# One root and one reciprocal per batch in two layer norms, and the cross attention's value product in two halves

## The chip, the cores and the metric

The kernel runs on one core of a Trainium2 chip. The metric is the device time of one execution in microseconds (us). The kernel before takes 4859.56 us, the median of three runs (4856.39 to 4865.3). Its profiled execution took 4851.99 us, 4850.3 us of it from the first to the last instruction. What this kernel's measurement can tell from no change is about 0.2%.

The engines of a core are TensorE (PE; its weight loads, PEld, are listed apart), VectorE (DVE), ScalarE (ACT), GpSimd (POOL) and SyncE (SP, which here only starts transfers). Each runs its own list of instructions in order, and they wait for each other by semaphores. Matrix products land in PSUM (8 banks of 512 float32 columns on 128 partitions); everything else is in SBUF.

## The reference

An encoder and decoder layer with relative position biases (8 batches, 1444 context tokens, 100 target tokens, width 128, 16 heads), and a second attention of ten picked target tokens over the context. All in float32. What bears on the change:

```python
def _ln(x, s, b):
    m = jnp.mean(x, axis=-1, keepdims=True)
    v = jnp.mean((x - m) ** 2, axis=-1, keepdims=True)
    return (x - m) * jax.lax.rsqrt(v + EPS) * s + b
x = src                                                   # the context
x = x + _mha(_ln(x, n1), _ln(x, n1), ..., eb)             # stages 1, 2 and the start of 3
h = _ln(x, enc_n2_s, enc_n2_b)                            # stage 3
x = x + (relu(h @ ff1.T + b1) @ ff2.T + b2); memory = x   # stage 3
y = y + _mha(_ln(y, n2), memory, ..., cb)                 # the cross stage
```

## The kernel before

The context is held with its 128 features on the partitions and its tokens along the free dimension, a batch in three chunks of 484, 484 and 476 tokens (`NC = 3`, `CH = 484`). A mean over the features is then a product with a 128x128 matrix of 1/128 (`mean_w`), which leaves the mean on every partition. The stages follow each other with a barrier between them:

- **Stage 1** (`norm_and_project_phase`, to about 316 us): the first encoder norm, then queries, keys and values, and the cutting of queries and keys into three bfloat16 pieces, batch by batch. DVE also prepares tables for stage 2 between batches: the band of position biases (after batches 0, 1 and 2) and step tables (after 3 to 6).
- **Stage 2** (`attention_phase`, to about 3556 us): encoder self attention. The diff does not touch it.
- **Stage 3** (`context_phase`, to about 4010 us): output projection, the second encoder norm, the feed forward layer, and keys and values for the two later attentions.
- **The target's self attention**, the **cross stage** (`target_cross_phase`, its key tiles from about 4266 to 4628 us), and the last attention.

**A norm before.** For each chunk: PE makes the mean (L189 in stage 1); DVE subtracts it (L314); POOL squares (L235); PE makes the variance with `mean_w` again (L194), so that it stands on all 128 partitions; ACT takes the root (L270); DVE inverts it (L318) and multiplies (L320); ACT applies scale and shift (L277). `var_ps` is one bank, so that the variance of the next chunk waits for the root of the one before. In stage 3 the same steps are L915, L1003, L879, L923, L968, L1007, L1009 and L974; after them come the feed forward products L930 and L934 with the ACT step L980 between.

**The order in stage 1.** In its loop PE does the norm's products of batch b+1 and then the projections of batch b (q L201, k L203, v L207); DVE does the whole norm of b+1, then the evictions of batch b (q L327, k L330, v L338), then its tables (steps L392); ACT does the roots of b+1, the cutting of b (L284 to L291), then scale and shift of b+1; POOL does the squares of b+1 and the twelve subtractions of the cutting of b (L241 to L247). DVE's next subtraction L314 overwrites what L277 reads, so it waits for that.

**The order in stage 3.** PE: the projections, means, the last attention's keys and values (L893, L898) of chunk 0, the variances, those keys and values of chunks 1 and 2, the feed forward. ACT follows with the evictions L951 and L958 in the same order, the three roots between those of chunk 0 and of chunk 1.

**The cross stage.** 96 key tiles (8 batches of 12, 121 keys each). Per tile PE makes scores in two halves of two head groups (`scores`, L1536 with the shift L1539, and L1533 in the first two tiles of a batch), four products for the maximum of a tile 14 further on (`maximum`, L1494, three banks `x_m_ps` in turn, emptied by DVE at L1617 and L1620), and the product of values and probabilities of the tile before (`multiply`, L1554, eight products, two passes each). ACT exponentiates each half (L1596). Scores and maximum products use one 32-row strip of the array per head group; the value product uses all rows of the tile and 17 of each 32 columns. The program orders them by hand: scores half 0, two maximum products, scores half 1, two maximum products, then all of the value product of the tile before. From tile 82 on there are no maximum products.

Of the kernel before, what the change touches and what calls it, by code (L numbers as in the profile page):

```python
# [16 lines left out]
SUB = 32  # L17
# [39 lines left out]

def done(n):

    return n + 1 + NC  # L60
# [16 lines left out]
def norm_and_project_phase(nc, m):  # L77
# [5 lines left out]
    with ctx:  # L83
# [4 lines left out]
        sd = sb("sd", [128, NC, CH], fp32)  # L88
# [17 lines left out]
        mean_ps, var_ps, q_ps, k_ps, v_ps = (ctx.enter_context(nc.psum_tensor(f"{n}_ps", [128, 512], fp32)) for n in ("mean", "var", "q", "k", "v"))  # L106
        (mean, centred, squared, var, dev, recip, scaled, normed, q_mm, k_mm, v_mm, q_out, k_out, v_out,
# [72 lines left out]
        def _(pe):  # L180
            for s in (mean, var, q_mm, k_mm, v_mm):
                pe.sem_inc(s, NC)

            def norm(b):
# [24 lines left out]

            pe.wait_ge(s_first, 16 * (3 + len(ROWV)))  # L210
            norm(0)
            pe.wait_ge(s_weights, 16)
# [48 lines left out]
        def _(act):  # L261
            for s in (dev, normed, q1, q2, k1, k2):
                act.sem_inc(s, NC)

            def deviate(b):
                for c in range(NC):
                    n, w = b * NC + c, CW[c]
                    act.wait_ge(var, done(n))
                    act.wait_ge(scaled, slot_free(n))
                    nc.scalar.activation(sd[:, c, 0:w], var_ps[:, 0:w], ACT.Sqrt, bias=m.eps[:, 0:1]).then_inc(dev, 1)  # L270
# [32 lines left out]
        def _(dve):  # L303
            for s in (centred, recip, scaled, q_out, k_out, v_out):
                dve.sem_inc(s, NC)
            nc.vector.memset(v[:, :, :, :], 0.0).then_inc(v_zero, 1)
            dve.wait_ge(v_zero, 1)

            def norm(b):
                for c in range(NC):  # L310
# [3 lines left out]
                    nc.vector.tensor_tensor(xc[:, c, 0:w], x[:, c, 0:w], mean_ps[:, 0:w], ALU.subtract).then_inc(centred, 1)  # L314
                for c in range(NC):
                    n, w = b * NC + c, CW[c]
                    dve.wait_ge(dev, done(n))
                    nc.vector.reciprocal(sd[:, c, 0:w], sd[:, c, 0:w]).then_inc(recip, 1)  # L318
                    dve.wait_ge(recip, done(n))
                    nc.vector.tensor_tensor(xc[:, c, 0:w], xc[:, c, 0:w], sd[:, c, 0:w], ALU.mult).then_inc(scaled, 1)  # L320

            def project(b):
                for c in range(NC):
# [71 lines left out]
            norm(0)  # L395
            edges()
            for b in range(B - 1):
                norm(b + 1)
                project(b)
# [407 lines left out]
def context_phase(nc, m):  # L807
# [6 lines left out]
    with ctx:  # L814
# [3 lines left out]
        x, att, inv, x1, xc, sq, sd, xn, kc, kl = (sb(f"c_{n}", [128, NC, CH], fp32) for n in ("x", "att", "inv", "x1", "xc", "sq", "sd", "xn", "kc", "kl"))  # L818
# [8 lines left out]
        passed = sem("c_passed")  # L827
# [54 lines left out]
        def _(pe):  # L882
            for s in (proj, mean, var, f2_mm, kl_mm, kc_mm, vl_mm, vc_mm):
                pe.sem_inc(s, NC)

# [15 lines left out]
            with hinted_loop(nc, pe, 0, B) as b:  # L901
# [9 lines left out]
                for c in range(NC):  # L911
                    n, w = b * NC + c, CW[c]
                    pe.wait_ge(x1_out, done(n))
                    pe.wait_ge(centred, bank_free(n))
                    nc.tensor.matmul(mean_ps[:, 0:w], m.mean_w[:, :], x1[:, c, 0:w], start=True, stop=True).then_inc(mean, 1)  # L915
# [3 lines left out]
                for c in range(NC):  # L919
                    n, w = b * NC + c, CW[c]  # L920
                    pe.wait_ge(squared, done(n))
                    pe.wait_ge(dev, bank_free(n))
                    nc.tensor.matmul(var_ps[:, 0:w], m.mean_w[:, :], sq[:, c, 0:w], start=True, stop=True).then_inc(var, 1)  # L923
                last_keys_values([1, 2])
# [1215 lines left out]
```

## Time and profile before

| | us | busiest engine | next |
|---|---|---|---|
| median of three runs | 4859.56 | | |
| the profiled execution | 4851.99 | | |
| its span | 4850.3 | PE 4345.4 | DVE 3651.7 |
| stage 1 (0 to 316) | 316 | DVE 213.39 | PE 169.66 |
| stage 2 (316 to 3556) | 3240 | PE 3143.68 | DVE 2853.14 |
| stage 3 (3556 to 4010) | 454 | PE 341.11 | ACT 172.06 |
| cross stage, key tiles (4266 to 4628) | 362 | PE 359.06 | DVE 224.66 |

Busy time is a sum over instructions and says nothing on who waited: in stage 1 no engine is busy for the whole of it. The rows are read as a chain through one batch or one tile: who starts when, and what ended its wait.

### The profile page before, as it was taken

The numbers are of one execution on the slowest core, as the hardware profiler recorded it, in microseconds if no ns is written. First come the engines' busy times: TensorE is split into PE (matmuls) and PEld (weight loads), VectorE is DVE, ScalarE is ACT, GpSimd is POOL, SyncE is SP. The second block draws the span as 40 slices with busy tenths as digits, with TensorE's granted clock in tenths as the row PEclk, the third lists the DMA queues.
The fourth block names the chain that finished last, engine by engine and source line by source line (L and its number), as shares of the span: only waits on it lengthen the run. The fifth ranks groups of instructions, "written<-read, shape, count | busy, mean of one in ns | idle before, by whom it ended". The sixth has DMA issues, their size and how long they took to land. (4 is left out here: it accounts for less than half of the span.)

```text
span 4850.3 us, 186902 instructions
## 1 busy us (share of the span) xinstructions
PE 4345.4 (90%) x70786; PEld 2368.8 (49%) x70786; DVE 3651.7 (75%) x7506; ACT 3047.6 (63%) x5487; POOL 1359.4 (28%) x2290
## 2 busy tenths in 40 slices
PE   4549999999999999999999999999967785799968
PEld 2224555555555555555555555555523334544436
DVE  6749998998988998899899899889833334566522
ACT  2226887887887878888788788778743441134422
POOL 5562332323323323233232332323112213200000
PEclk6669999999999999999999999999989997689988
DMA  3541111111111111112111111111123323101012
GB/s 106 143 115 42 41 47 47 41 50 41 47 44 38 49 44 44 50 38 50 44 43 47 38 47 47 41 49 39 25 59 103 94 84 82 40 21 32 21 41 65
DMA packets 203967, 259.39 MB, mean 53 GB/s; under 512 B 121004, under 2 KB 162012, under 8 KB 203091
## 3 DMA queue, kind: packets, MB, share of 16 engines
q0 software_dynamic: 91136, 145.97, 11.7%
q1 hardware_dynamic: 112082, 102.51, 7.7%
q8 instruction: 583, 9.55, 0.8%
q14 instruction: 166, 1.35, 0.1%
HBM read 183.82 MB, written 61.86 MB: 51 GB/s over the span
## 5 line engine op out<-in xcount | busy, mean ns | idle before, releaser
L645 DVE CUSTOM_DVE_ANT_0 a_ps<-a_ps,strip 121x722 f32<-121x722 f32 (+1 forms) x3072 | 2746.5, 932 | 346.9 <-PE a_ps L696 228.9
L785 ACT ACTIVATE probs<-b_ps 121x482 f32<-121x482 f32 (+3 forms) x4608 | 2475.1, 572 | 676.3 <-PE b_ps L714 375.4
L711 PE MATMUL b_ps<-queries,keys 111*32 111x482 bf16 (+3 forms) x18432 | 1792.6, 368 | 40.0 <-PE o_ps L725 39.8
L696 PE MATMUL a_ps<-keys,queries 108*32 108x361 bf16 (+1 forms) x24576 | 1537.3, 322 | 57.3 <-DMA v_in<-d_v 29.6
L725 PE MATMUL o_ps<-probs,values 121*32 121x361 f32 x12288 | 1222.5, 467 | 1.8 <-ACT result L791 1.4
L696 PEld LDWEIGHTS a_ps<-keys,queries 108*32 108x32 bf16 (+1 forms) x24576 | 563.9, 96 | 645.8 <-DVE tops L645 370.9
L711 PEld LDWEIGHTS b_ps<-queries,keys 111*32 111x32 bf16 (+1 forms) x18432 | 542.6, 96 | 512.8 <-ACT probs L785 275.2
L714 PE MATMUL b_ps<-band,ident 96*32 96x284 bf16 (+44 forms) x8704 | 652.3, 246 | 0.0
L528 POOL DMA_DIRECT2D queries<-d_qp x384 | 223.8, 583 | 1246.4 <-PEq L755 1201.4
L725 PEld LDWEIGHTS o_ps<-probs,values 121*32 121x32 f32 x12288 | 373.9, 111 | 168.3 <-issue 2.1
L645 DVE DVE_READ_ACCUMULATOR2_ANT tops<- 121x1 f32 (+1 forms) x3072 | 434.3, 141 | 0.0
L714 PEld LDWEIGHTS b_ps<-band,ident 96*32 96x32 bf16 (+1 forms) x8704 | 296.1, 97 | 184.8 <-issue 120.2
L1596 ACT ACTIVATE x_probs<-x_s_ps 121x800 f32<-121x800 f32 x192 | 153.7, 837 | 256.5 <-PE x_s_ps L1539 255.0
L1494 PE MATMUL x_m_ps<-x_keys,x_qs 32*100 32x481 f32 (+1 forms) x768 | 288.8, 667 | 3.9 <-POOL x_qs L1470 2.0
L544 POOL CAST pieces<-shift 121x12 bf16<-121x12 f32 x128 | 24.9, 195 | 772.7 <-DVE shift L652 772.7
L529 POOL DMA_DIRECT2D keys<-d_kp x384 | 219.8, 572 | 38.7 <-issue 25.0
L1620 DVE TENSOR_REDUCE x_tops<-x_m_ps 100x1 f32<-100x481 f32 x256 | 156.3, 653 | 72.3 <-PE x_m_ps L1494 71.9
L519 POOL TENSOR_SCALAR strip<-strip,edges 121x1331 f32<-121x1331 f32 (+1 forms) x64 | 189.7, 2964 | 16.4 <-POOL strip L519 9.6
L1536 PE MATMUL x_s_ps<-x_qs,x_keys 32*121 32x400 f32 (+1 forms) x768 | 165.5, 530 | 0.0
L1014 DVE SCALAR_TENSOR_TENSOR c_x<-c_f_ps,vec,c_x 128x484 f32<-128x484 f32 (+1 forms) x24 | 17.3, 719 | 149.4 <-PE c_f_ps L934 149.4
L1494 PEld LDWEIGHTS x_m_ps<-x_keys,x_qs 32*100 32x100 f32 x768 | 88.1, 176 | 75.6 <-DVE x_tops L1620 37.7
L189 PE MATMUL mean_ps<-x,mean_w 128*128 128x484 f32 (+1 forms) x48 | 41.3, 958 | 85.9 <-DVE xc L314 74.1
(250 smaller groups left out, 3434.2 us busy)
## 6 DMA issues: line engine op xcount, KB each, us to landing
band<-d_band POOLq DMA_DIRECT2D x128, 213.0 KB, 3.0
queries<-d_qp POOLq DMA_DIRECT2D x384, 67.7 KB, 2.6
keys<-d_kp POOLq DMA_DIRECT2D x384, 67.7 KB, 2.8
strip<-in_line POOLq DMA_DIRECT2D x48, 328.0 KB, 3.9
keys<-d_step POOLq DMA_DIRECT2D x128, 101.5 KB, 3.2
d_att<-result SPq DMA_DIRECT2D x512, 11.3 KB
d_vc<-c_vc SPq DMA_DIRECT2D x24, 257.1 KB
x_vals<-d_vc SPq DMA_DIRECT2D x8, 771.4 KB
```

What stands on the lines that cost most here:

```text
L519: nc.gpsimd.tensor_scalar(part, part, edges[p:w, side:side + 1], None, ALU.subtract).then_inc(strip_ready[i], 1)
L528: pool.dma_start(queries[j][24 * s:24 * s + 24, 0:T], src).then_inc(loaded[j], 16)
L529: pool.dma_start(keys[j][24 * s:24 * s + 24, :], m.d_kp[b, :, bass.ds(first, HD), :]).then_inc(loaded[j], 16)
L645: nc.vector.tensor_tensor_reduce(out=block_ps, in0=block_ps, in1=strip[i][0:rows, x0:x0 + HALF].rearrange("p (c x) -> p c x", c=2), scale= ...
L696: last = nc.tensor.matmul(a_ps[p:p + w, 2 * half + c, 0:KC], queries[j][0:A_ROWS, KT * t + p:KT * t + p + w], keys[j][0:A_ROWS, HALF * hal ...
L711: last = nc.tensor.matmul(b_ps[p:p + w, c, 0:QL[c]], keys[j][0:ROWS, KT * t + p:KT * t + p + w], queries[j][0:ROWS, QS[c]:QS[c] + QL[c]], ...
L714: last = nc.tensor.matmul(b_ps[p:p + w, c, a - QS[c]:z - QS[c]], ident3[:, 0:w], band[j][:, i, w0:w0 + z - a], start=False, stop=True, ski ...
L725: last = nc.tensor.matmul(o_ps[32 * q:32 * q + 32, 0:QC], values[j][0:rows, t, :], probs[0:rows, t % 2, QC * q:QC * q + QC], start=(t == 0 ...
L785: nc.scalar.activation(probs[0:rows, t % 2, QS[c]:QS[c] + QL[c]], b_ps[0:rows, c, 0:QL[c]], ACT.Exp).then_inc(exp_out, 1)
L1494: nc.tensor.matmul(m_ps[0:Q, bank, 0:w], qs[v % XSLOTS][32 * g:32 * g + 32, k, :], keys[v % XSLOTS][32 * g:32 * g + 32, lo:lo + w], start= ...
L1536: nc.tensor.matmul(s_ps[0:rows, g, 0:GHEADS * Q], keys[j][32 * g:32 * g + 32, KT * t:KT * t + rows], qs[j][32 * g:32 * g + 32, :, :].rearr ...
L1620: nc.vector.tensor_reduce(tops[v % 2][:, h, c:c + 1], m_ps[0:Q, n % BANKS, 0:XC], AX.X, ALU.max).then_inc(emptied, 1)
```

## The change

Norms of stages 1 and 3: the three variances of a batch go to three strips of 32 partitions of one bank (`SUB = 32`; a 32 column slice of `mean_w` is the weight), so that one root and one reciprocal on 96 partitions serve the three chunks. Three products with `pick`, a matrix that has a one in the first row of each strip, then spread each chunk's reciprocal to 128 partitions of a PSUM bank, and DVE multiplies from there. In stage 1 these banks are new (`r_ps`); in stage 3 they are the two banks of the feed forward product and that of the mean. In stage 1 DVE's loop is also rewritten: the evictions of chunk 0 of batch b come before the reciprocal of b+1, those of chunks 1 and 2 after it. Cross stage: the value product is issued in two halves, each behind the half of the exponentials that it needs.

```diff
+def make_pick(dve, nc, pick, signal, first):
+    nc.vector.memset(pick[:, :], 0.0).then_inc(signal, 1)
+    dve.wait_ge(signal, first + 1)
+    for c in range(NC):
+        nc.vector.memset(pick[SUB * c:SUB * c + 1, :], 1.0).then_inc(signal, 1)
...
 # stage 1, PE
                     pe.wait_ge(squared, done(n))
-                    pe.wait_ge(dev, bank_free(n))
-                    nc.tensor.matmul(var_ps[:, 0:w], m.mean_w[:, :], sq[:, c, 0:w], start=True, stop=True).then_inc(var, 1)
+                    if c == 0:
+                        pe.wait_ge(dev, b + 1)
+                    nc.tensor.matmul(var_ps[SUB * c:SUB * c + SUB, 0:CH], m.mean_w[:, 0:SUB], sq[:, c, 0:CH], start=True, stop=True).then_inc(var, 1)
+            def spread_deviation(b):
+                pe.wait_ge(recip, b + 2)
+                for c in range(NC):
+                    n, w = b * NC + c, CW[c]
+                    pe.wait_ge(scaled, slot_free(n))
+                    nc.tensor.matmul(r_ps[:, c, 0:w], pick[SUB * c:SUB * c + SUB, :], sd[SUB * c:SUB * c + SUB, 0:w], start=True, stop=True).then_inc(spread, 1)
...
                 norm(b + 1)
                 project(b)
+                spread_deviation(b + 1)
...
 # stage 1, ACT
             def deviate(b):
-                for c in range(NC):
...
+                n = b * NC + NC - 1
+                act.wait_ge(var, done(n))
+                act.wait_ge(spread, slot_free(n))
+                nc.scalar.activation(sd[:, :], var_ps[0:SUB * NC, 0:CH], ACT.Sqrt, bias=m.eps[0:SUB * NC, 0:1]).then_inc(dev, 1)
...
 # stage 1, DVE
             for b in range(B - 1):
                 norm(b + 1)
-                project(b)
+                project(b, (0,))
+                invert(b + 1)
+                project(b, (1, 2))
+                scale(b + 1)
...
 # stage 3, PE
                 last_keys_values([1, 2])
+                pe.wait_ge(recip, b + 2)
+                pe.wait_ge(relu, b * (4 * NC) + 2)
+                pe.wait_ge(centred, done(b * NC + NC - 1))
+                for c in range(NC):
+                    nc.tensor.matmul(wide[c][:, 0:CW[c]], pick[SUB * c:SUB * c + SUB, :], sd[SUB * c:SUB * c + SUB, 0:CW[c]], start=True, stop=True).then_inc(spread, 1)
+                pe.wait_ge(scaled, done(b * NC + 1))
...
 # cross stage, PE
                 scores(n // NT, n % NT, 0)
                 if v < B:
                     maximum(v, t, ORDER[0:2])
+                if n:
+                    multiply((n - 1) // NT, (n - 1) % NT, 1)
                 scores(n // NT, n % NT, 1)
                 if v < B:
                     maximum(v, t, ORDER[2:4])
-                if n:
-                    multiply((n - 1) // NT, (n - 1) % NT)
                 if t == 0:
                     specials(v)
+                multiply(n // NT, n % NT, 0)
```

The copy of a batch's result (L1588) moves on ACT from the second tile of the next batch to the first, and SP's and ACT's waits on `multiplied` count halves.

DVE in the loop of stage 1, from one subtraction of the mean to its tables, before:

```order
L314 TENSOR_TENSOR xc<-x,mean_ps 128x476
L318 RECIPROCAL sd<-sd 128x484
L320 TENSOR_TENSOR xc<-xc,sd 128x484
L318 RECIPROCAL sd<-sd 128x484
L320 TENSOR_TENSOR xc<-xc,sd 128x484
L318 RECIPROCAL sd<-sd 128x476
L320 TENSOR_TENSOR xc<-xc,sd 128x476
L327 TENSOR_SCALAR q<-q_ps,vec 128x484
L330 TENSOR_SCALAR k<-k_ps,vec 128x484
L338 TENSOR_TENSOR v<-v_ps,rowv 121x4x16x8
L327 TENSOR_SCALAR q<-q_ps,vec 128x484
```

And the same place now (L339, L343, L349, L356, L359 and L367 are the same steps in the new file):

```order
L339 TENSOR_TENSOR xc<-x,mean_ps 128x476
L356 TENSOR_SCALAR q<-q_ps,vec 128x484
L359 TENSOR_SCALAR k<-k_ps,vec 128x484
L367 TENSOR_TENSOR v<-v_ps,rowv 121x4x16x8
L343 RECIPROCAL sd<-sd 96x484
L356 TENSOR_SCALAR q<-q_ps,vec 128x484
L359 TENSOR_SCALAR k<-k_ps,vec 128x484
L367 TENSOR_TENSOR v<-v_ps,rowv 121x4x16x8
```

Chunk 0's evictions now stand ahead of the one reciprocal; the three multiplications (L349) have moved behind the evictions of chunk 2.

PE in stage 3 around the variances (`c_var_ps`), before:

```order
L893 MATMUL c_k_ps<-c_x,w 128x484
L898 MATMUL c_v_ps<-w,c_x 121x128 x4
L923 MATMUL c_var_ps<-c_sq,mean_w 128x484 x2
L923 MATMUL c_var_ps<-c_sq,mean_w 128x476
L893 MATMUL c_k_ps<-c_x,w 128x484
L898 MATMUL c_v_ps<-w,c_x 121x128 x4
```

And now, from the variances to the spreading products:

```order
L963 MATMUL c_var_ps<-c_sq,mean_w 32x484 x3
L930 MATMUL c_k_ps<-c_x,w 128x484
L935 MATMUL c_v_ps<-w,c_x 121x128 x4
L930 MATMUL c_k_ps<-c_x,w 128x476
L935 MATMUL c_v_ps<-w,c_x 121x128 x3
L935 MATMUL c_v_ps<-w,c_x 113x128
L965 REGISTER_ALU
L966 ISA
L969 MATMUL c_f_ps<-c_sd,c_pick 128x484 x2
L969 MATMUL c_mean_ps<-c_sd,c_pick 128x476
```

The variances keep their place; the spreading stands behind the keys and values of chunks 1 and 2, and the feed forward follows it.

PE in one ordinary tile of the cross stage (`x_s_ps` scores, `x_m_ps` maximum, `x_o_ps` value product), before:

```order
L1536 MATMUL x_s_ps<-x_qs,x_keys 121x400 x2
L1539 MATMUL x_s_ps<-x_shift,x_ones 121x400 x2
L1494 MATMUL x_m_ps<-x_keys,x_qs 100x481 x2
L1536 MATMUL x_s_ps<-x_qs,x_keys 121x400 x2
L1539 MATMUL x_s_ps<-x_shift,x_ones 121x400 x2
L1494 MATMUL x_m_ps<-x_keys,x_qs 100x481 x2
L1554 MATMUL x_o_ps<-x_probs,x_vals 17x200 x8
```

And now:

```order
L1584 MATMUL x_s_ps<-x_qs,x_keys 121x400 x2
L1587 MATMUL x_s_ps<-x_shift,x_ones 121x400 x2
L1542 MATMUL x_m_ps<-x_keys,x_qs 100x481 x2
L1601 MATMUL x_o_ps<-x_probs,x_vals 17x200 x4
L1584 MATMUL x_s_ps<-x_qs,x_keys 121x400 x2
L1587 MATMUL x_s_ps<-x_shift,x_ones 121x400 x2
L1542 MATMUL x_m_ps<-x_keys,x_qs 100x481 x2
L1601 MATMUL x_o_ps<-x_probs,x_vals 17x200 x4
```

Four of the eight products (the second half of the tile before) now stand between the two halves of the scores; the other four, at the end, belong to the tile itself.

## Rows read from the trace of the kernel before

**Rows 1.** Windows view, two stages; columns are named in the first line.

```profile
core 0: us, PE busy (x) PEld busy (x) DVE busy (x) ACT busy (x) POOL busy (x), PEclk, DMA share, GB/s
0.00:316.00 316.00, 169.66 (x384) 78.48 (x384) 213.39 (x188) 88.78 (x145) 169.49 (x148) 0.69 0.44 124
3556.00:4010.00 454.00, 341.11 (x979) 162.19 (x980) 156.59 (x123) 172.06 (x265) 91.78 (x120) 0.90 0.29 90
```

**Rows 2.** Timeline, one batch of stage 1: start, duration, engine, line, operation, [idle before].

```profile
193.11 0.66 DVE L314 TENSOR_TENSOR xc<-x,mean_ps 128x484 f32<-128x484 f32 x1 [2.36 <-ACT xn L277]
...
198.30 1.82 PE L194 MATMUL var_ps<-sq,mean_w 128*128 128x484 f32 x2
...
200.94 3.18 DVE L318 RECIPROCAL sd<-sd 128x484 f32<-128x484 f32 x1 [1.74 <-ACT sd L270]
...
212.24 0.71 DVE L327 TENSOR_SCALAR q<-q_ps,vec 128x484 f32<-128x484 f32 x1
...
213.76 1.10 POOL L241 TENSOR_TENSOR q<-q,qp 128x484 f32<-128x484 f32 x1 [11.83 <-ACT qp L284]
...
219.19 0.96 PE L203 MATMUL k_ps<-xn,w 128*128 128x476 f32 x2
...
221.73 4.97 DVE L392 TENSOR_SCALAR steps<-tile_ind,dsel 96x1444 bf16<-96x1444 bf16 x4
...
225.52 2.13 ACT L277 ACTIVATE xn<-xc,vec 128x484 f32<-128x484 f32 x3
...
226.63 0.64 DVE L314 TENSOR_TENSOR xc<-x,mean_ps 128x484 f32<-128x484 f32 x1
```

**Rows 3.** Timeline, an earlier batch of stage 1, with the band's cutting.

```profile
80.06 0.66 DVE L314 TENSOR_TENSOR xc<-x,mean_ps 128x484 f32<-128x484 f32 x1
...
108.89 2.75 DVE L377 CAST band_piece<-band 128x4544 bf16<-128x4544 f32 x1
...
111.67 5.66 DVE L378 TENSOR_TENSOR rest<-band,band_piece 128x4544 f32<-128x4544 f32 x1
...
119.69 0.66 DVE L314 TENSOR_TENSOR xc<-x,mean_ps 128x484 f32<-128x484 f32 x1 [2.36 <-ACT xn L277]
```

**Rows 4.** Timeline, one batch of stage 3, around its norm.

```profile
3762.30 0.98 PE L923 MATMUL c_var_ps<-c_sq,mean_w 128*128 128x484 f32 x2
...
3763.99 1.28 ACT L968 ACT_TABLE_LOAD   x1
...
3765.29 0.66 ACT L968 ACTIVATE c_sd<-c_var_ps,eps 128x484 f32<-128x484 f32 x1
...
3765.98 3.18 DVE L1007 RECIPROCAL c_sd<-c_sd 128x484 f32<-128x484 f32 x1 [5.48 <-ACT c_sd L968]
...
3774.34 0.66 ACT L958 ACTIVATE c_vl<-c_v_ps 121x384 f32<-121x384 f32 x2 [0.36 <-PE c_v_ps L898]
...
3778.89 0.78 ACT L974 ACTIVATE c_xn<-c_xc,vec 128x476 f32<-128x476 f32 x1 [2.54 <-DVE c_xc L1009]
...
3779.58 1.20 ACT L980 ACTIVATE hid<-c_f_ps,vec 128x484 f32<-128x484 f32 x2
```

**Rows 5.** Timeline, one ordinary key tile of the cross stage.

```profile
4433.04 0.18 PEld L1536 LDWEIGHTS x_s_ps<-x_qs,x_keys 32*121 32x121 f32 x2 [0.33 <-issue]
...
4433.95 0.50 PE L1536 MATMUL x_s_ps<-x_qs,x_keys 32*121 32x400 f32 x2
...
4434.23 0.67 DVE L1617 CUSTOM_DVE_ANT_0 x_m_ps<-x_m_ps,x_bias 100x482 f32<-100x482 f32 x1 [1.23 <-PE x_m_ps L1494]
...
4435.01 1.05 PE L1494 MATMUL x_m_ps<-x_keys,x_qs 32*100 32x482 f32 x2
...
4435.98 0.47 PEld L1554 LDWEIGHTS x_o_ps<-x_probs,x_vals 121*17 121x17 f32 x16 [0.73 <-ACT x_probs L1596]
...
4436.79 0.18 PEld L1536 LDWEIGHTS x_s_ps<-x_qs,x_keys 32*121 32x121 f32 x2 [0.33 <-issue]
```

**Rows 6.** Timeline, weight loads of the value product late in the cross stage.

```profile
4603.51 0.47 PEld L1554 LDWEIGHTS x_o_ps<-x_probs,x_vals 121*17 121x17 f32 x16 [0.46 <-issue]
...
4608.18 0.47 PEld L1554 LDWEIGHTS x_o_ps<-x_probs,x_vals 121*17 121x17 f32 x16 [0.46 <-issue]
```

More of the change, by code:

```diff
@@ L87, in norm_and_project_phase @@
         sq = sb("sq", [128, NC, CH], fp32)
-        sd = sb("sd", [128, NC, CH], fp32)
+        sd = sb("sd", [SUB * NC, CH], fp32)
+        pick = sb("pick", [SUB * NC, 128], fp32)
         xn = sb("xn", [128, NC, CH], fp32)
@@ L106, in norm_and_project_phase @@
         mean_ps, var_ps, q_ps, k_ps, v_ps = (ctx.enter_context(nc.psum_tensor(f"{n}_ps", [128, 512], fp32)) for n in ("mean", "var", "q", "k", "v"))
+        r_ps = ctx.enter_context(nc.psum_tensor("r_ps", [128, NC, 512], fp32))
+        spread, picked = (nc.alloc_semaphore(f"p1_{n}") for n in ("spread", "picked"))
         (mean, centred, squared, var, dev, recip, scaled, normed, q_mm, k_mm, v_mm, q_out, k_out, v_out,
@@ L180, in _ @@
         def _(pe):
-            for s in (mean, var, q_mm, k_mm, v_mm):
+            for s in (mean, var, q_mm, k_mm, v_mm, spread):
                 pe.sem_inc(s, NC)
@@ L314, in norm, with invert, scale, project @@
                     nc.vector.tensor_tensor(xc[:, c, 0:w], x[:, c, 0:w], mean_ps[:, 0:w], ALU.subtract).then_inc(centred, 1)
+            def invert(b):
+                dve.wait_ge(dev, b + 2)
+                nc.vector.reciprocal(sd[:, :], sd[:, :]).then_inc(recip, 1)
+            def scale(b):
                 for c in range(NC):
                     n, w = b * NC + c, CW[c]
[L317 to L323, printed above, removed]
+                    dve.wait_ge(spread, done(n))
+                    nc.vector.tensor_tensor(xc[:, c, 0:w], xc[:, c, 0:w], r_ps[:, c, 0:w], ALU.mult).then_inc(scaled, 1)
+            def project(b, chunks=range(NC)):
+                for c in chunks:
                     n, w = b * NC + c, CW[c]
@@ L817, in context_phase @@
         den = sb("den", [B * H, T], fp32)
[L818 removed]
+        x, att, inv, x1, xc, sq, xn, kc, kl = (sb(f"c_{n}", [128, NC, CH], fp32) for n in ("x", "att", "inv", "x1", "xc", "sq", "xn", "kc", "kl"))
+        sd, pick = sb("c_sd", [SUB * NC, CH], fp32), sb("c_pick", [SUB * NC, 128], fp32)
         hid = sb("hid", [128, NC, 4, CH], fp32)
@@ L984, in _ @@
         def _(dve):
-            for s in (x1_out, centred, recip, scaled, mem):
+            dve.sem_inc(recip, 1)
+            for s in (x1_out, centred, scaled, mem):
                 dve.sem_inc(s, NC)
+            nc.vector.memset(sq[:, NC - 1, CW[NC - 1]:CH], 0.0).then_inc(picked, 1)
+            make_pick(dve, nc, pick, picked, 1)
             nc.vector.memset(vc[:, :, :, :, :], 1.0).then_inc(v_zero, 1)
@@ L1550, in multiply @@
                         pe.wait_ge(copied, b)
-                for r in range(2):
-                    for i in range(4):
-                        p = 4 * r + i
-                        last = nc.tensor.matmul(o_ps[32 * i:32 * i + PAIR, 2 * Q * r:2 * Q * r + 2 * Q], vals[b % 2][0:rows, t, PAIR * p:PAIR * p + PAIR],
-                                                probs[n % 2][0:rows, p // 2, 2 * Q * (p % 2):2 * Q * (p % 2) + 2 * Q], start=(t == 0 and r == 0), stop=(t == NT - 1), skip_group_check=True)
+                for i in range(4):
+                    p = 4 * half + i
+                    last = nc.tensor.matmul(o_ps[32 * i:32 * i + PAIR, 2 * Q * half:2 * Q * half + 2 * Q], vals[b % 2][0:rows, t, PAIR * p:PAIR * p + PAIR],
+                                            probs[n % 2][0:rows, p // 2, 2 * Q * (p % 2):2 * Q * (p % 2) + 2 * Q], start=(t == 0 and half == 0), stop=(t == NT - 1), skip_group_check=True)
                 last.then_inc(multiplied, 1)
```

66 lines of the change are left out of this document (37 added, 29 removed).

## The prediction

> **What bounds the kernel now.** I read the windows of the stages first, then, since busy shares hide who waits, the timeline of one batch or tile of each stage that the change touches. The reader is to see that in none of the three is an engine full: in stage 1 DVE works 213.39 of 316 us and PE 169.66, in stage 3 PE 341.11 of 454 [rows 1]. What counts there is a chain through one batch.
>
> In stage 1 the chain of a batch takes 33.52 us, from one subtraction of the mean (193.11) to the next (226.63) [rows 2]. Three legs: 7.83 us to the first reciprocal (200.94); 11.30 us of three reciprocals of 3.18 us and three multiplications on DVE until the first query eviction (212.24); then 1.5 us to POOL's first subtraction (213.76), which has waited 11.83 us for it, and 11.76 us of subtractions until ACT may write `xn` (225.52), for which the next batch's subtraction waits. DVE's step tables (221.73, 4.97 us) lie beside POOL's work and end at 226.70, level with it. In the batch before which the band is cut the chain takes 39.63 us, with 8.43 us of cutting on DVE (108.89 to 117.33) ahead of the wait for `xn` [rows 3].
>
> In stage 3 the chain through the norm goes variance (3762.30), table load, root (3765.29), reciprocal (3765.98), two more of these, and the last `xn` (3778.89); only behind it, in ACT's order, comes the first ReLU, at 3779.58 [rows 4].
>
> In the cross stage a tile takes 3.75 us (4433.04 to 4436.79). PE's first round (scores of half 0 and two maximum products beside them, in different strips of rows) takes 0.91 us (to 4433.95); DVE's first reduction starts at 4434.23; the last maximum product, which needs the bank that this reduction empties, runs 1.05 us from 4435.01; the value product follows at 4435.98 and takes 0.81 us [rows 5]. So PE stands idle before 4435.01, and the whole value product lies behind the wait.
>
> **Stage 1, step by step.** The variances: the first ends at 198.30 + 1.82 = 200.12, 7.0 us into the batch. The other two need no root between them now. One fp32 product of this size takes 1.82 us at that point and 0.96 us at 219.19, after a run without gaps [rows 2]; the new run is longer, so I take 1.2 us each, and 1.0 for the queries of chunk 0 behind them: their eviction starts at 10.5 us in the place of 19.13. POOL starts 1.5 us later, at 12.0. DVE evicts queries, keys and values of chunk 0 (three of about 0.72 us, priced by the row at 212.24) until 12.8, inverts until 16.0, and only then evicts the queries of chunk 1; they reach POOL at 17.3, when chunk 0 has kept it until 12.0 + 4 × 1.10 = 16.4: a bubble of 0.9 us. `xn` can start at 12.0 + 11.76 + 0.9 = 24.7 us in the place of 32.41. DVE: six evictions of 0.72 with about 0.5 of waits for PE until 20.8, the spreading 1.05 (a product with 32 rows and 482 columns takes that [rows 5]; the three sit in different strips of rows and can run side by side, as the score products do), three multiplications of 0.66 until 23.0, the step tables until 27.8. So DVE, not POOL, now ends the batch: 27.8 in the place of 33.52, a gain of 5.7 us.
>
> That is for the batches with step tables, three of them, and the first batch, where DVE also ends the chain: 4 × 5.7 = 22.8. The two with cutting: 23.0 + 8.43 = 31.4 if DVE ends them, 33.7 if `xn` is late by 2.3 us as now; 32.1, so 7.5 each, 15. After the last batch nothing of DVE follows, and `xn` counts: 7.7. Sum 45.5, say **46 us**. The very first norm trades two reciprocals against variances that come later and the spreading; I cost it at nothing. Four small memsets for `pick` lie beside the first loads.
>
> Both ends: if PE stays at the price of 1.82 us throughout, variances, three chunks and spreading push DVE's tables to the old end, and only the two cutting batches (2.5 us each) and the last one (3) gain: 8. If POOL's bubble vanishes and no table delays DVE, the gain is 7.7 in all eight: 62.
>
> **Stage 3.** The first variance ends at 3763.28; two more of 0.98 end at 3765.24. ACT's table load (1.28) and root (0.66), now behind all three, end at 3767.2, the reciprocal at 3770.4. PE spreads at once: keys and values of chunks 1 and 2 stand ahead of it, but ACT's evictions of them, which before took 4.6 us after the last root (to 3775.0), now follow the root at 3767.2 and end by 3771.9, PE's part before that. Spreading 1.05, three multiplications 0.66 each: 3773.4; last `xn` 0.78: the first ReLU at 3774.2 in the place of 3779.58. PE's first feed forward product, ready by 3773.9, hides behind the last `xn`. 5.3 us × 8 batches = **42 us**. Ends: three spreads one after another at twice the price (5 us more than side by side in the worst case, half of it hidden) leave 2.5 each, 20; a root that finds its table loaded, with the spreading quite hidden, gives 6.3 each, 50.
>
> **Cross stage.** The half of the earlier tile now fills PE's wait, since DVE's first reduction still starts after the first round: 0.91 + 0.5 + 0.91 = 2.3 us are over before the last maximum product could have ended (3.0). That product stays where it is, and behind it stands half a value product. What half costs: 0.40 if all of the 0.81 scales, 0.57 if only the 0.47 us of weight loads do and the 0.33 of idle behind them stays [rows 5]; I take 0.5. Gain 0.31 us in the 68 tiles that have maximum products and no L1533; nothing in the 14 with it, where PE has more to do ahead of the wait. In the last 14 tiles PE is the bound: two tiles take 4.67 us, 2.33 each [rows 6], because both halves of the scores run beside each other; a half product between them ends that: 2 × (0.91 + 0.5) = 2.82, a loss of 0.49 × 14 = 7. Net **14 us**. Ends: halves at 0.40 and a tail that loses nothing, 28; halves at the full 0.81, no gain per tile and 1.1 us lost in each of the 14: a loss of 15.
>
> The row shows that PE loads no weights for 0.46 us ahead of a value product and 0.33 us behind it [rows 5, 6]. The Trainium skill (TensorEngine Tiling (Array Packing), Tiling Modes, Key Properties) says that a change of tiling mode, not just of tile, drains the array; score and value products differ in mode, so that the halves double the changes. By that rule without these rows only the tail's loss has a reason; without the rule the tail would be as before and each tile would gain 0.40, 28 us in all. The idle in the rows agrees with the rule.
>
> **Sum.** 46 + 42 + 14 = 102. Against the profiled execution's own 4851.99 (span 4850.3) that is 4750; the median shown is 4859.56, 7.6 above it, so the forecast is 4859.56 − 102 = **4757 us**. All ends at once give 4719 and 4847.
>
> **Rivals.**
> - *PE's pace in stage 1.* The products there stay at 1.82 us since gaps remain. For it: the variance at 198.30 and what precedes it. Against: 0.96 at 219.19 after a shorter run than the new one. Stage 1 gives 8: total 64, 4795 us. Chance 0.15.
> - *The spreading takes the place of the reciprocals in stage 3*, strip after strip at the slow pace: 20 there, total 80, 4780 us. Chance 0.12; both of these together, 4818 us, 0.04.
> - *Slower: halved products cost more than the norms bring.* In the cross stage, before and behind every value product, PE's weight loads stand idle 0.73 and 0.33 us. If each half pays these in full, with no wait to hide in, a tile costs 1.06 us more, 96 tiles 102 us, against 88 from the norms: 4873 us. It decides from 0.92 us a tile. Against it: the 0.73 is the wait for the last maximum product and not a price of the change. Chance 0.04.
> - *Nothing to be seen*: parts of these cancel, or the roots' and spreading's waits land on the chain in both norms. Chance 0.03.
>
> **How the numbers follow.** The forecast holds with 0.62; its own range is 4735 to 4780. With the first two rivals, faster by over 0.2% (9.7 us, about what a measurement of this kernel can tell) has 0.93, no change 0.03, slower 0.04. The range 4722 to 4808 leaves out the two norm rivals together, no change, slower, and some 0.06 below it.
>
> **What would show it.** Right: one reciprocal a batch at 3.18 us in stages 1 and 3 each; stage 1's ordinary period near 28 us, ended by the tables on DVE; ReLU 5 us earlier after the norm in stage 3, period shorter by that; cross tiles near 3.4 us and a longer tail. Wrong: DVE waiting for `r_ps` in stage 1, or PE products of 1.8 us through the whole batch; a spreading of 3 us and more; cross tiles of 3.7 us or above, with PE waiting twice.

## The result, and the profile after

The changed kernel takes 4901.82 us (median of 6 runs, 4891.37 to 4912.97), the kernel before 4860.26 beside it (6 runs). The ratio is 1.0085, with a 95% interval of 1.0065 to 1.0105: slower by 0.85%. The forecast was 4757 us; the time lies 94 us above the upper end of its range (4808). The profiled execution of the changed kernel took 4894.44 us, its span 4892.8.

The windows view, cut at the stages, says where. The attention stage is cut at its first and its last product and the others at like places in both kernels, to about a microsecond; the waits between the stages are in the rows, which are therefore longer than those of [rows 1]. Columns as in [rows 1]. The rows are stage 1, the attention stage, stage 3, the stage behind it (s), the cross stage, and the last stage (l). First the kernel before:

```profile
0.00:339.00 339.00, 169.68 (x388) 78.53 (x390) 213.56 (x191) 90.06 (x146) 183.47 (x173) 0.68 0.45 126
339.00:3551.60 3212.60, 3143.08 (x63996) 1730.62 (x64000) 2852.97 (x6400) 2535.11 (x4735) 999.97 (x1936) 0.99 0.18 43
3551.60:4065.00 513.40, 367.56 (x1112) 179.60 (x1104) 175.84 (x140) 180.15 (x279) 108.98 (x131) 0.88 0.31 93
4181.00:4692.00 511.00, 462.28 (x4000) 214.77 (x3999) 294.18 (x627) 173.41 (x223) 13.16 (x15) 0.88 0.11 31
4692.00:4850.30 158.30, 126.99 (x765) 94.63 (x763) 39.51 (x72) 43.64 (x81) 1.94 (x6) 0.89 0.21 61
```

The same stages of the changed kernel:

```profile
0.00:283.00 283.00, 147.05 (x436) 59.83 (x440) 159.18 (x180) 80.54 (x130) 179.72 (x173) 0.76 0.56 150
283.00:3635.40 3352.40, 3189.36 (x63996) 1772.43 (x63992) 2855.73 (x6400) 2537.42 (x4735) 997.42 (x1936) 0.98 0.17 42
3635.40:4114.00 478.60, 359.66 (x1160) 175.83 (x1152) 119.76 (x129) 169.37 (x263) 108.80 (x131) 0.88 0.33 99
4230.00:4731.00 501.00, 453.10 (x4003) 194.23 (x4004) 295.04 (x629) 180.53 (x223) 13.07 (x15) 0.87 0.11 31
4731.00:4892.80 161.80, 130.82 (x765) 96.37 (x764) 39.50 (x72) 43.62 (x81) 1.92 (x6) 0.87 0.21 60
```

Every stage that the diff touches is shorter: stage 1 by 56.0 us, stage 3 by 34.8, the cross stage by 10.0, together 100.8 where 102 were forecast (that the sum fits so well is in part luck, as the part on the prediction says). Stage s, left out here, takes 116 us in both, the last one 3.5 more. The attention stage, of which no line was changed, takes 139.8 us more. Together: -100.8 + 139.8 + 3.5 = +42.5, the difference of the two spans.

In that stage the engines' work is what it was (DVE 2855.73 us against 2852.97, ACT 2537.42 against 2535.11); PE's idle time is not. The costliest PE line of the page (line, operation, count; busy time, mean ns; idle time and what ended it) had 40.0 us of idle time ahead of it in the kernel before, all but 0.2 for a product on PE, and has 136.9 in the changed kernel, most of it ended by "issue":

```profile
L711 PE MATMUL b_ps<-queries,keys 111*32 111x482 bf16 (+3 forms) x18432 | 1792.6, 368 | 40.0 <-PE o_ps L725 39.8
```

```profile
L745 PE MATMUL b_ps<-queries,keys 111*32 111x482 bf16 (+3 forms) x18432 | 1830.9, 371 | 136.9 <-issue 96.1
```

"Issue" means that PE waited for nothing that the profile shows. The waits view of PE for 400 to 3500 us splits it (total, times, longest):

```profile
PE b_ps L745 <- issue: 95.9, 42, 3.4
PE b_ps L745 <- PE o_ps L759: 37.5, 120, 0.3
```

Nearly all of it is in some thirty gaps of 3 us, one in every iteration of PE's loop over four units (L797, 31 iterations). The timeline of PE around one of them (start, duration, operation, [idle before]):

```profile
1380.92 0.80 PE L759 MATMUL o_ps<-probs,values 121*32 121x361 f32 x8
1384.64 0.59 PE L745 MATMUL b_ps<-queries,keys 111*32 111x482 bf16 x4 [2.92 <-issue]
...
1386.14 0.91 PE L730 MATMUL a_ps<-keys,queries 108*32 108x361 bf16 x8
...
1388.97 0.49 PE L730 MATMUL a_ps<-keys,queries 108*32 108x361 bf16 x8
```

PE stands for 2.92 us between the last product of one iteration and the first of the next, and then runs slowly: eight products of L730 take 0.91 us just behind the gap and 0.49 us a little later. The windows view of the same place shows why (the granted clock is the number after POOL):

```profile
1381.00:1384.60 3.60, 0.72 (x16) 0.06 (x4) 1.69 (x4) 0.71 (x2) 0.00 (x0) 0.99 0.02 7
1384.60:1388.70 4.10, 3.78 (x44) 2.09 (x48) 1.95 (x4) 1.94 (x4) 0.00 (x0) 0.59 0.01 4
1388.70:1395.00 6.30, 6.30 (x137) 3.56 (x141) 4.99 (x11) 4.93 (x10) 3.38 (x6) 1.00 0.22 46
```

After the gap the granted clock is 0.59 over 4.1 us, a mix of the two levels of 2.4 and 1.2 GHz, which costs 4.1 x 0.41 = 1.7 us of work on top of the gap. Over all 30 iterations the lower clock costs 1.5 us each by the trace, and 0.06 in the kernel before. So an iteration pays about 3.2 us of standing (95.9 over 30) and about 1.5 of slow clock; 30 x 4.7 = 140.

What stands in the gap is not a wait but the loop's own branch. The view of one source line counts instructions of each operation, with their duration in ns (least/median/most). Before, and after:

```profile
L763 PEldq COMPARE_BRANCH  x31: 88/467/732, 505.1 to 3480.4; - x31
```

```profile
L797 PEldq COMPARE_BRANCH  x31: 88/3545/3918, 450.0 to 3569.1; - x31
```

The back edge takes 3545 ns where it took 467; only the last, which isn't taken, is quick in both. And the queue that brings instructions moved more (page, queues: packets, MB, share), first before, then after:

```profile
q8 instruction: 583, 9.55, 0.8%
```

```profile
q8 instruction: 612, 10.03, 0.8%
```

A packet of it is 16,384 bytes. In the kernel before 17 of them start in an iteration of the attention loop, one every 5.8 us, while PE goes through 4263 instructions in 98.8 us, 23 ns each: so a packet is a block of some 250 instructions. The Trainium skill (Runtime: NRT & Kernel Launch, Instruction fetch mechanics) gives these blocks the same size, 16 KiB or 256 instructions, and says that a taken branch to a block that isn't at hand stops the engine until it has been fetched; the trace agrees with both, with the size as near as this count goes.

The touched stages answer to the rows of before like this. One batch of stage 1, as in [rows 2]:

```profile
158.63 0.65 DVE L339 TENSOR_TENSOR xc<-x,mean_ps 128x484 f32<-128x484 f32 x1
...
163.95 2.96 PE L206 MATMUL var_ps<-sq,mean_w 128*32 128x484 f32 x6
...
167.96 0.72 DVE L356 TENSOR_SCALAR q<-q_ps,vec 128x484 f32<-128x484 f32 x1 [3.25 <-PE q_ps L220]
...
170.25 3.16 DVE L343 RECIPROCAL sd<-sd 96x484 f32<-96x484 f32 x1
...
176.74 1.08 PE L213 MATMUL r_ps<-sd,pick 32*128 32x484 f32 x6
...
179.55 4.86 DVE L421 TENSOR_SCALAR steps<-tile_ind,dsel 96x1444 bf16<-96x1444 bf16 x4
...
184.34 0.64 DVE L339 TENSOR_TENSOR xc<-x,mean_ps 128x484 f32<-128x484 f32 x1
```

One reciprocal of 3.16 us, the first eviction 9.33 us into the batch (10.5 forecast), the three spreads side by side in 1.08 us (1.05), and the batch ended by DVE's step tables, after 25.71 us (27.8; before 33.52). It is the shortest of the three batches with step tables; the other two take 28.0 and 26.5 us.

One batch of stage 3, as in [rows 4]:

```profile
3828.89 1.01 PE L963 MATMUL c_var_ps<-c_sq,mean_w 128*32 128x484 f32 x6
...
3830.18 1.28 ACT L1013 ACT_TABLE_LOAD   x1
3831.48 0.66 ACT L1013 ACTIVATE c_sd<-c_var_ps,eps 96x484 f32<-96x484 f32 x1
3832.17 3.17 DVE L1053 RECIPROCAL c_sd<-c_sd 96x484 f32<-96x484 f32 x1 [5.48 <-ACT c_sd L1013]
3835.59 0.68 PE L969 MATMUL c_f_ps<-c_sd,c_pick 32*128 32x484 f32 x2 [0.84 <-DVE c_sd L1053]
...
3837.44 2.15 ACT L1019 ACTIVATE c_xn<-c_xc,vec 128x484 f32<-128x484 f32 x3 [2.00 <-DVE c_xc L1057]
...
3840.30 0.66 ACT L1025 ACTIVATE hid<-c_f_ps,vec 128x484 f32<-128x484 f32 x1 [0.70 <-PE c_f_ps L976]
```

From the first root to the first ReLU 8.82 us instead of the 14.29 of [rows 4]; the mean over the eight batches is 8.6 instead of 13.6. One tile of the cross stage, from one first half of a value product (4467.95) to the next, as in [rows 5]:

```profile
4467.95 0.54 PE L1601 MATMUL x_o_ps<-x_probs,x_vals 121*17 121x200 f32 x8
...
4469.45 0.54 PE L1601 MATMUL x_o_ps<-x_probs,x_vals 121*17 121x200 f32 x8
...
4471.29 0.54 PE L1601 MATMUL x_o_ps<-x_probs,x_vals 121*17 121x200 f32 x8
```

3.34 us. By the starts of the exponentials on ACT two ordinary tiles in three take 3.34 us and the third 3.41, where before they took 3.68 and 3.75 (that of [rows 5] is one of 3.75): 0.34 us less. In the last tiles one half follows the other after 1.50 us (4642.24, 4643.75), so a tile takes 3.0 us instead of the 2.33 of [rows 6].

### The profile page after: what moved, and what is told of

Its sections match the earlier page's. It is cut to its first block and busy times, and to the rows that moved or that the text cites. A ratio compares the mean times of both kernels' runs of the same rounds, so it can differ in the third digit from the quotient of the medians.

```text
span 4892.8 us, 187135 instructions
## 1 busy us (share of the span) xinstructions
PE 4356.9 (89%) x70882; PEld 2370.5 (48%) x70882; DVE 3544.1 (72%) x7484; ACT 3036.7 (62%) x5455; POOL 1352.8 (28%) x2290
## 5 line engine op out<-in xcount | busy, mean ns | idle before, releaser
L745 PE MATMUL b_ps<-queries,keys 111*32 111x482 bf16 (+3 forms) x18432 | 1830.9, 371 | 136.9 <-issue 96.1
L730 PE MATMUL a_ps<-keys,queries 108*32 108x361 bf16 (+1 forms) x24576 | 1568.7, 324 | 56.2 <-DMA v_in<-d_v 30.5
L759 PE MATMUL o_ps<-probs,values 121*32 121x361 f32 x12288 | 1241.6, 470 | 0.4 <-ACT probs L819 0.4
L730 PEld LDWEIGHTS a_ps<-keys,queries 108*32 108x32 bf16 (+1 forms) x24576 | 593.4, 97 | 642.9 <-DVE tops L679 361.8
L745 PEld LDWEIGHTS b_ps<-queries,keys 111*32 111x32 bf16 (+1 forms) x18432 | 560.4, 97 | 618.8 <-ACT probs L819 273.4
L748 PE MATMUL b_ps<-band,ident 96*32 96x284 bf16 (+40 forms) x8704 | 659.3, 248 | 0.0
L1542 PE MATMUL x_m_ps<-x_keys,x_qs 32*100 32x481 f32 (+1 forms) x768 | 261.7, 674 | 2.9 <-POOL x_qs L1518 2.0
L1584 PE MATMUL x_s_ps<-x_qs,x_keys 32*121 32x400 f32 (+1 forms) x768 | 181.1, 548 | 0.0
L1025 ACT ACTIVATE hid<-c_f_ps,vec 128x484 f32<-128x484 f32 (+1 forms) x96 | 63.5, 661 | 80.2 <-PE c_f_ps L976 74.7
L976 PE MATMUL c_f_ps<-c_xn,w 128*128 128x484 f32 (+1 forms) x192 | 97.7, 647 | 14.4 <-DVE c_xc L1057 14.4
```

What stands on the lines that cost most here:

```text
L730: last = nc.tensor.matmul(a_ps[p:p + w, 2 * half + c, 0:KC], queries[j][0:A_ROWS, KT * t + p:KT * t + p + w], keys[j][0:A_ROWS, HALF * hal ...
L745: last = nc.tensor.matmul(b_ps[p:p + w, c, 0:QL[c]], keys[j][0:ROWS, KT * t + p:KT * t + p + w], queries[j][0:ROWS, QS[c]:QS[c] + QL[c]], ...
L748: last = nc.tensor.matmul(b_ps[p:p + w, c, a - QS[c]:z - QS[c]], ident3[:, 0:w], band[j][:, i, w0:w0 + z - a], start=False, stop=True, ski ...
L759: last = nc.tensor.matmul(o_ps[32 * q:32 * q + 32, 0:QC], values[j][0:rows, t, :], probs[0:rows, t % 2, QC * q:QC * q + QC], start=(t == 0 ...
L1542: nc.tensor.matmul(m_ps[0:Q, bank, 0:w], qs[v % XSLOTS][32 * g:32 * g + 32, k, :], keys[v % XSLOTS][32 * g:32 * g + 32, lo:lo + w], start= ...
L1584: nc.tensor.matmul(s_ps[0:rows, g, 0:GHEADS * Q], keys[j][32 * g:32 * g + 32, KT * t:KT * t + rows], qs[j][32 * g:32 * g + 32, :, :].rearr ...
```

## The experiments

My theory A: the change puts 26 instructions ahead of PE's attention loop, and the back edge is slow because the loop now stands 26 places later in PE's stream of instructions. The 26: the spreading stands once ahead of stage 1's loop and once in it, three fp32 products each, every one of which is two weight loads and two matmuls in the trace (x6 of both in one batch): 24. The other two are, by PE's rows in the two traces, one semaphore step more ahead of the loop, and in it four register steps more and three semaphore steps fewer. Theory B: the new tiles, PSUM banks or transfers disturb the attention stage. To move the loop without the change, small products are put into PE's program where it waits for the first queries, keys and values: they take 0.51 us in e1 and 3.23 in e2, and PE then still waits 7.16 and 4.61 us, so they cost no time there (the 15 us in the text on e1 are too many). A product of one bf16 column is two instructions.

```
             pe.wait_ge(constants_in, 16 * (2 * SLOTS + 1))
+            for _ in range(13):     # 13 in e1, 115 in e2, 51 in e3
+                nc.tensor.matmul(o_ps[0:32, 0:1], ident3[:, 0:32], ident3[:, 0:1], start=True, stop=True)
```

**e1, the kernel before and 26 instructions.** 

> The kernel before, with 13 small matmuls (one column each, 26 rows in the trace: a weight load and a matmul each) put on PE ahead of its first attention matmul, where PE waits 15 us for the queries anyway. That is as many PE instructions as the change adds ahead of PE's attention loop; nothing else of the change is in it. Theory A (place of the loop): PE's back edge takes 3.3 to 3.9 us instead of 0.47 in the changed kernel because the loop stands 26 instructions later in PE's stream; then it does so here too, the attention stage is about 140 us longer, and the time is 4990 to 5000 us. Theory B (the tiles, buffers or transfers of the change slow the attention stage): back edges of 0.47 us, 4860 us.

Measured: 5005.08 us (4 runs), ratio to before 1.0288 (1.0267 to 1.0310). The attention stage takes 3361.0 us (+148.4), and its back edges, median 3579 ns, are those of the changed kernel:

```profile
L765 PEldq COMPARE_BRANCH  x31: 88/3579/3905, 508.7 to 3634.4; - x31
```

Nothing of the change is in this kernel; theory B has no part in the stall.

**e2, the changed kernel and 230.** 

> The changed kernel with 115 such small matmuls (230 instructions) at the same place. 26 and 230 are 256. Theory A: the place matters by blocks of 256 instructions, so the loop is where it stood before with respect to them; back edges of about 0.47 us, the attention stage 3213 us as in the kernel before instead of 3353, and 4902 - 140 = 4762 us. (The Trainium skill, Runtime: NRT & Kernel Launch, section Instruction fetch mechanics, has blocks of 256 instructions; no run here shows that yet.) Theory B: the attention stage stays at 3353 us, and the time is 4902 to 4907 us.

Measured: 4751.59 us (4 runs), ratio to before 0.9778 (0.9761 to 0.9794), so 2.2% faster than before. The branch, and the stages that answer to the table above:

```profile
L799 PEldq COMPARE_BRANCH  x31: 88/453/752, 447.9 to 3425.9; - x31
```

```profile
0.00:282.00 282.00, 149.30 (x555) 63.15 (x559) 159.20 (x180) 80.56 (x130) 180.08 (x173) 0.76 0.56 151
282.00:3496.50 3214.50, 3145.30 (x63996) 1729.33 (x63992) 2853.68 (x6400) 2532.92 (x4735) 999.92 (x1936) 0.99 0.18 43
3496.50:3973.00 476.50, 358.52 (x1160) 174.93 (x1152) 120.00 (x129) 169.51 (x263) 109.04 (x131) 0.89 0.33 100
4089.00:4590.00 501.00, 453.11 (x4003) 194.22 (x4003) 295.23 (x629) 180.66 (x223) 13.09 (x15) 0.87 0.11 31
4590.00:4749.00 159.00, 129.03 (x765) 96.72 (x763) 39.60 (x72) 43.62 (x81) 1.93 (x6) 0.88 0.21 61
```

The attention stage is back at 3214.5 us, 1.9 above before, and the stages that the change touches keep their gain: 57.0, 36.9 and 10.0 us. A shift by 256 acts here as no shift. This is the version that beats both kernels.

**e3, the changed kernel and 102 (128 more than before in all).** 

> The changed kernel with 51 small matmuls (102 instructions; 128 more than before in all). It tells apart two forms of theory A. A1: the fetch of the loop's head is begun when PE reaches the block in which the branch stands; the further into its block the branch stands, the more of the 3.5 us is over by then. An attention iteration of about 4270 PE instructions takes 99 us, 23 ns each, so 102 more are 2.4 us: back edges of 1.0 to 1.5 us, and 4902 - 30 x 2.4 = 4830 us or less. A2: all or nothing: 3.5 us and 4902 us, or 0.47 us and 4762 us. Theory B: 4902 us.

Measured, one run: 4959.61 us, back edges 3192 ns. A1 as I had put it is wrong: 102 places further took only 0.35 us off the branch. A2 is not right either, since the stage grew by another 68 us. The timeline of PE shows a second stall in each iteration, some 3 us behind the first (more on it below the table):

```profile
1405.34 0.59 PE L747 MATMUL b_ps<-queries,keys 111*32 111x482 bf16 x4 [2.50 <-issue]
...
1408.66 0.48 PE L732 MATMUL a_ps<-keys,queries 108*32 108x361 bf16 x2 [0.97 <-issue]
```

**e4, third stage and cross stage alone.**

```
 norm_and_project_phase: as before
 context_phase, cross stage: as changed
```

> The kernel before with the change's third stage and cross stage alone: norm_and_project_phase, which comes ahead of the attention stage, is as before. Theory A: the attention loop stands where it stood, its back edges take 0.47 us, and what was forecast for these two stages is all that is seen: 4860 - 42 - 14 = 4804 us (from the two traces rather -30 - 13, so 4817). Theory B, if it is the later stages' tiles that slow the attention stage: 4860 + 140 - 43 = 4957 us.

Measured: 4811.75 us (4 runs), ratio 0.9899 (0.9883 to 0.9916); back edges 453 ns, attention stage 3217.1 us. The new tiles of the later stages do nothing to it; the gain lies between my two figures.

**e5, the kernel before without the branch hint.** The trace shows a BRANCH_PREFETCH_HINT on PE at the head of each iteration. Here that one instruction is left out:

```
-            with hinted_loop(nc, pe, 0, (NU - 4) // SLOTS) as it:
+            with nc.Fori(0, (NU - 4) // SLOTS, engines=[pe.engine]) as it:
```

> The kernel before, its attention loop on PE built without the branch hint at the loop's head (one PE instruction fewer; nothing else moves). Theory C: the back edge is quick in the kernel before only because the hint has the loop's first block of instructions fetched ahead of the branch, and in the changed kernel the hint fails; then without it all 30 back edges take 3.3 to 3.9 us, queue 8 moves 29 or 30 blocks of 16384 bytes more (612 to 613 packets instead of 583), and the time is 4990 to 5005 us, as with 26 instructions more. Rival: the hint does nothing, and the back edge is quick for another reason: 0.47 us, 583 packets, 4860 us.

Measured, one run: 4986.44 us, 611 packets, and

```profile
L763 PEldq COMPARE_BRANCH  x31: 83/3618/3882, 506.8 to 3609.1; - x31
```

The loop without its hint behaves as the loop 26 places later does with it. So in the changed kernel the hint is there but brings nothing.

**e6 and e7, the kernel before and 160 or 192.** The same edit with 80 and 96 products.

> The kernel before with 80 small matmuls (160 instructions) ahead of the attention loop. Theory D: what decides is how many blocks of 256 instructions the loop touches. Its 4262 instructions are 16.65 blocks; it touches 17 where its head lies in the first 90 places of a block, 18 in the other 166. +0 and +256 are quick, +26 and +128 slow, so the head of before lies at most 26 places ahead of the border at 90, and quick places are then from -64...-90 to 0...+25. +160 is -96: slow, 3.2 to 3.9 us an edge, 612 packets, 4990 to 5060 us. Theory E: the quick places are a wider stretch, half of a block or more: 0.47 us, 4860 us.

> The same with 96 small matmuls (192 instructions). Theory D: +192 is -64, inside the quick stretch: 0.47 us an edge, 583 or 584 packets, 4860 us. Theory E: quick as well. If the quick stretch is a narrow one about the place of before (less than 64 wide), slow: 4990 to 5060 us.

Measured, one run each: 5077.24 us with edges of 2575 ns and 613 packets; 4889.98 us with 1455 ns and 583. Theory D had the packets right to within one, and that +160 is slow, but not the durations: an edge is not either quick or slow.

**e8, stage 1 alone, as changed.** Third and cross stage as before, no padding.

> The change's first stage alone (norm_and_project_phase and its buffers), third and cross stage as before, no padding. Theory A: the 26 instructions that stand ahead of the attention loop are all in this part, so it has both the gain of the stage, 57 us by the two traces (46 forecast), and the slow back edges, 140 us: 4860 - 57 + 140 = 4943 us, 30 edges of 3.3 to 3.9 us. Theory B, if the later stages' tiles slow the attention stage: 4860 - 57 = 4803 us.

Measured, one run: 4944.20 us, attention stage 3359.6 us, edges 3547 ns. The part that gains most is the one that moves the loop.

**e9 and e10, the kernel before and 224 or 12.**

> The kernel before with 112 small matmuls (224 instructions) ahead of the attention loop. Theory F: while PE works through a block of 256 instructions, the fetch of the next one starts at a fixed place in it; if the branch stands behind that place in its block, the hint makes that fetch the loop's head, and the further behind, the earlier the head is there. The head's fetch started 0.14 us ahead of the branch with +160, 1.16 with +192, 2.15 with +256 (the changed kernel with 230), and the back edges were 2.58, 1.46 and 0.45 us. +224 lies midway between the last two: fetch about 1.65 us ahead, back edges 0.8 to 1.0 us, 583 or 584 packets, 4865 to 4875 us. Theory D in its plain form (17 blocks are quick, 18 slow): 0.47 us, 4858 us.

> The same with 6 small matmuls (12 instructions). Theory F: at some place between +0 and +26 the branch passes into the next block, where its fetch starts only when the branch is taken. +12 is then either still in the old block, with the head's fetch 2.2 to 2.5 us ahead, edges of 0.45 us or less, 583 packets and 4855 us, or in the new one, with edges of 3.5 us, 612 packets and 4985 to 5005 us; nothing between. If the stall grew slowly from +0 to +26 (a theory of distances without a border), edges of about 1.9 us and 4910 us.

Measured, one run each: 4895.68 us with edges of 1227 ns, and 4879.53 us with 462 ns. +224 is slower than theory F's straight line had it (its head's packet starts 1.38 us ahead, not 1.65). +12 has the quick edge; yet its attention stage takes 3227.3 us, 14.7 more than before, spread over all iterations (median 99.3 us against 98.8), and I could not settle why. It is not shown to belong to the place: e9, measured beside it, has 12 us more than its longer edges explain as well (35.1 us, of which 30 x 0.76 are 23), while e7 and e2 have -2 and +2.

All places together. "Head's packet" is the start of the instruction packet that I take for the loop's first block, against the start of the branch, median of 30 edges; the clock is the mean granted clock of the attention stage:

| moved by | run | back edge, us | head's packet, us | packets | attention stage, us | clock |
|---|---|---|---|---|---|---|
| 0 | before | 0.47 | -2.17 | 583 | 3212.6 | 0.99 |
| 12 | e10 | 0.46 | -2.15 | 582 | 3227.3 | 0.99 |
| 26 | e1 | 3.58 | +1.01 | 612 | 3361.0 | 0.98 |
| 26 | after | 3.55 | +1.02 | 612 | 3352.4 | 0.98 |
| 128 | e3 | 3.19 | +0.65 | 613 | 3420.6 | 0.96 |
| 160 | e6 | 2.58 | -0.11 | 613 | 3422.6 | 0.97 |
| 192 | e7 | 1.46 | -1.14 | 583 | 3240.7 | 0.99 |
| 224 | e9 | 1.23 | -1.38 | 583 | 3247.7 | 0.99 |
| 256 | e2 | 0.45 | -2.15 | 584 | 3214.5 | 0.99 |
| no hint | e5 | 3.62 | +1.02 | 611 | 3336.8 | 0.98 |

The back edge takes what is left of the fetch when the branch comes. In every row the branch ends 2.5 to 2.7 us after the head's packet has started (the two columns' difference), whether that was 2.2 us ahead of the branch or 1.0 behind it.

Which packet is the head's is worked out, since the trace doesn't tell what a packet holds. In the kernel before the packet that follows the one at -2.17 starts at +1.21 (median), when the branch is over. Without the hint (e5) a packet starts at -2.18 as well, but the branch doesn't end until 2.6 us after a further one, at +1.02; so it is the packet at -2.2 that the hint turns to the loop's head. In the changed kernel the packet ahead of the branch starts at -3.33, and the branch again waits for a further one, at +1.02; I take the first for the block in which the branch itself stands. Where the edge is slow an iteration has one block more. From one branch to the next, in the kernel before (1396.07 to 1494.88) and in the changed one (1380.84 to 1484.50):

```profile
q8 instruction: 17, 0.28, 1.3%
```

```profile
q8 instruction: 18, 0.29, 1.1%
```

The second stall of e3 is one of the same kind, and e6 has it too (PE's issue waits there are 65.7 and 55.6 us, on two lines). It ends 2.7 us (e3) and 2.6 (e6) after the start of the packet behind the head's (medians of 30). On PE's queue of weight loads it comes 33 rows into the iteration in e3 and 16 in e6. Of a product's two instructions one is on that queue, so 17 rows are some 34 instructions, and e6's loop stands 32 further: the later in its block the head stands, the sooner the next block is wanted. So these two have shorter edges than the changed kernel and yet the longest stages.

What fits all places: the hint makes one regular block fetch bring the loop's head, but only if the branch stands far enough into its own block for that fetch to come first. With 12 more the branch is still at the end of a block; somewhere from 13 to 26 it passes into the next one, and from there on the head is asked for only when the branch is taken. The 10 runs show the two ends and the repeat after 256; that the hint acts in this way, and where in a block the fetch is started, is inferred, and not measured by itself.

## Why the prediction was wrong

The step that failed is the one without a term: the attention stage was left out of the sum because the diff does not touch it. It measured +139.8 us, more than all the terms together, and no rival stood for it; the slower rival (halved products, 4873 us) would have come near the time for a wrong reason. With the loop back in its place (e2) the same change takes 4751.59 us, 5.4 from the 4757 forecast. That nearness is in part luck: by the windows stage 1 gave 11 us more than forecast there, stage 3 and the cross stage 5 and 4 less.

Point by point:

- *Stage 1, -46 us.* Right in its mechanism, too small: -56.0 (-57.0 in e2). The tables end the ordinary batch as forecast, but the three such batches take 28.0, 25.7 and 26.5 us, where 27.8 was forecast for each. In the one shown the three variances run together in 2.96 us, where 1.82 + 1.2 + 1.2 were assumed. The two batches with cutting gain 10.2 and 8.3 us instead of 7.5, and the way from the first norm to the second, costed at nothing, gains 2.4. The forecast's own sum has a slip: 20.8 + 1.05 + 3 x 0.66 is 23.8, not 23.0; measured, the multiplications end 21.0 us into the batch. The rival of a slow pace throughout did not come.
- *Stage 3, -42 us.* Right in its mechanism, too large: -34.8 (-36.9 in e2; from the last attention product to the stage's last result -35.2 and -35.5). From root to root over seven batches the mean period fell from 53.8 us to 48.8 in e2, 5.0 each where 5.3 were forecast. Two terms were off, one each way. The three variances run side by side in 1.01 us, where 0.98 + 1.96 were counted. From the root on, the forecast's figures leave 7.7 us to the ReLU (3766.5 to 3774.2) and the trace has 8.82: the spreading takes 1.33 us from the reciprocal to the first multiplication instead of 1.05, and the first feed forward product, which was to hide behind the last `xn`, holds the ReLU for 0.70. In e2 the seven periods are 34.8 us, the eighth batch gives only 1.9 from its root to the stage's last result, and 1.2 are lost where the stage starts (50.2 us from the last attention product to the first root, 49.1 before).
- *Cross stage, -14 us.* Right for the tiles, -10.0 in all: from the first exponential to the last the stage is 12.8 us shorter, of which 21.6 are gained in the 82 tiles with maximum products (21 forecast) and 8.8 lost in the tail (7 forecast; 0.67 us a tile instead of 0.49). The window has -10.0 because some 3 us are lost in it ahead of the first exponential and behind the last, where the forecast had no term; I have not itemised them.
- *Everything else at nothing.* The count of what is moved was made in time and queues, not in places of PE's program. The diff showed what was needed: `spread_deviation` stands once ahead of stage 1's loop on PE and once in it, both ahead of the attention loop. And the trace of before had a sign, as it now looks, of a loop that depends on its fetch. Its long loop's back edge took 467 ns, against 216 to 228 in PE's short loops:

```profile
L213 PEldq COMPARE_BRANCH  x7: 88/228/251, 58.9 to 285.1; - x7
L901 PEldq COMPARE_BRANCH  x8: 80/216/238, 3639.1 to 4014.2; - x8
```

Its price, however, 3.1 us an edge and half as much again in clock, could not be read there; the rival could have been named, with 30 edges and an unknown price.

## What to carry to other kernels

Before costing a change, count the instructions that it puts ahead of a long loop on its engine, not only those on the path. This loop of 4263 instructions was fetched anew in every iteration (17 or 18 blocks), and a shift by 26 places cost each back edge 3.1 us and a slow clock after it. Only PE's loop was tried here. In the trace after, look first at the duration of every loop's branch and at the packets of the instruction queue; a stage that grew though nothing in it was changed is their sign. Cheap instructions in a place where the engine waits anyway move the loop, and tell in one run whether the place is the cause.

## What the runs showed of the hardware

- A hinted back edge on PE took from 0.45 to 3.6 us with the loop's place alone, and the same again after 256 instructions (0.47 and 0.45). By the medians it ended 2.5 to 2.7 us after the start of one packet of 16,384 bytes in all ten runs of the table.
- The cost of a 3 us stop of PE was half as much again: after it the granted clock was 0.59 over 4.1 us. With back edges of 1.2 to 1.5 us (e7, e9) the stage's mean granted clock was 0.99, as before the change.
- With two stops an iteration (e3) the stage lost 206 us against e2. The two issue waits of PE below are 104 of it; the mean granted clock fell from 0.99 to 0.96, some 100 us of 3420.6.

```profile
PE b_ps L747 <- issue: 75.0, 29, 2.8
...
PE a_ps L732 <- issue: 29.1, 29, 1.7
```
